# Eleven more edge spectra made in the node stage, and the spectral products in two instructions

### Which function is being tuned?

```python
# layer 1: max over incoming edges, then layer norm
e = relu((x[dst] - x[src]) @ theta_w.T + theta_b + x[src] @ phi_w.T + phi_b)
x = layernorm(x + segment_max(e, dst))            # nodes without edges: 0
# layer 2: circular correlation with the edge features
def ccorr(a, b):
    return irfft(conj(rfft(a)) * rfft(b), n=256)
msg = ccorr(x[src], edge_attr_256) @ w_in
agg = segment_sum(msg, dst) * deg_isqrt
h = agg + w_bias + ccorr(x, loop_rel) @ w_loop
x = layernorm(x + tanh(batchnorm(h)))
```

### What does the change do?

The node stage makes a spectrum on every fourth tile, 23 in all. Twelve go to `ahead_e` as before; the other eleven, for the edge tiles 1, 5, ..., 41, go through the SBUF tile `going` to `spectra` in HBM, and the convolution stage loads them in place of the edge features. In the convolution stage the edge transform has a PSUM tile of its own (`ps_e`), the products and their sum lie in SBUF (`prod`, `z`), and ScalarE writes two more copies of the node spectrum, halves exchanged and one of them scaled by `sig`, so that the products take two instructions and the sum one.

```diff
+        def edge_tile(i):
+            return 4 * (i // 2) + (3 if i % 2 == 0 else 1)
+        def stored(t):
+            return t > 0 and t % 4 == 1 and t // 4 < ET // 4 - 1
         def done_ahead(t):
-            return t % 4 == 3
+            return t % 4 == 3 or stored(t)
...
                 def copy_spectrum(w):
-                    i, k = divmod(w.t, 8)
-                    if k != 5 or i >= ET // 4:
+                    i, k = divmod(w.t - 5, 4)
+                    if k or not 0 <= i < MADE:
                         return
                     act.wait_ge(p_fe, i + 1)
-                    nc.scalar.activation(ahead_e[:, i, :, :], ps_x[:, w.slot(2), :, :], ACT.Copy).then_inc(p_fec, 1)
+                    if i % 2 == 0:
+                        dest = ahead_e[:, i // 2, :, :]
+                    else:
+                        need(act, p_sp, 16 * (i // 2))
+                        dest = going[:, :, :]
+                    nc.scalar.activation(dest, ps_x[:, w.slot(2), :, :], ACT.Copy).then_inc(p_fec, 1)
+                def store_spectrum(w):
...
+                    act.wait_ge(p_fec, i + 1)
+                    act.dma_start(spectra[i // 2:i // 2 + 1, :, :].rearrange("o p n -> (o p) n"),
+                                  going[:, :, :].rearrange("p c n -> p (c n)")).then_inc(p_sp, 16)
...
                 def dft_e(w):
                     if done_ahead(w.t):
                         return
                     pe.wait_ge(b_ef, (others(w.t) + 1) * 2)
+                    need(pe, b_prod, max([u + 1 for u in range(w.t) if not done_ahead(u)], default=0))
                     for of in range(2):
-                        need(pe, b_sc, (w.t - 1) * C + of + 1)
-                        transform(ps_z, fold_e[:, others(w.t) % 2, :, :], of).then_inc(b_fe, 1)
+                        mm = transform(ps_e[:, 0, :, :], fold_e[:, others(w.t) % 2, :, :], of)
+                    mm.then_inc(b_fe, 1)
...
                 def spectrum_x(w):
-                    nc.scalar.activation(fx[:, w.slot(2), :, :], ps_fx[:, :, :], ACT.Copy).then_inc(b_fxc, 1)
+                    s = w.slot(2)
+                    nc.scalar.activation(fx[:, s, 0, :, :], ps_fx[:, :, :], ACT.Copy).then_inc(b_fxc, 1)
+                    nc.scalar.activation(fx[:, s, 1, 0, :], ps_fx[:, 1, :], ACT.Copy)
+                    nc.scalar.activation(fx[:, s, 1, 1, :], ps_fx[:, 0, :], ACT.Copy, scale=sig[:, 0:1]).then_inc(b_fxc, 1)
...
                 def multiply(w):
-                    v.tensor_tensor(out=by_cos[:, :, :], in0=fx[:, s, :, :],
-                                    in1=cosines.broadcast_to([P, 2, TILE]), op=ALU.mult).then_inc(b_part, 1)
-                    v.tensor_tensor(out=ps_z[:, 0, :], in0=fx[:, s, 1, :], in1=sines, op=ALU.mult)
-                    v.scalar_tensor_tensor(out=ps_z[:, 1, :], in0=fx[:, s, 0, :], scalar=sig[:, 0:1],
-                                           in1=sines, op0=ALU.mult, op1=ALU.mult).then_inc(b_prod, 1)
+                    v.tensor_tensor(out=prod[:, 0:1, :, :], in0=fx[:, w.slot(2), 0:1, :, :], in1=spectrum,
+                                    op=ALU.mult)
+                    dve.wait_ge(b_fxc, (w.t + 1) * 2)
+                    v.tensor_tensor(out=prod[:, 1:2, :, :], in0=fx[:, w.slot(2), 1:2, :, :], in1=spectrum,
+                                    op=ALU.mult).then_inc(b_prod, 1)
                     dve.wait_ge(b_prod, w.t + 1)
-                    v.tensor_tensor(out=ps_z[:, :, :], in0=ps_z[:, :, :], in1=by_cos[:, :, :],
+                    need(dve, b_sc, w.t * C)
+                    v.tensor_tensor(out=z[:, :, :], in0=prod[:, :, 0, :], in1=prod[:, :, 1, :],
                                     op=ALU.add).then_inc(b_z, 1)
```

More of the change, by code:

```diff
@@ L108, in gnn_kernel @@
     x1 = nc.dram_tensor("x1", (N, D), F32, kind="Internal").ap()
+    spectra = nc.dram_tensor("spectra", (ET // 4 - 1, P, 2 * TILE), F32, kind="Internal").ap()
     h_t = nc.dram_tensor("h_t", (NT, P, C * TILE), F32, kind="Internal").ap()
@@ L535, in part @@
             return cols[:, c, :].rearrange("p (j n) -> p j n", j=J)[:, :, 0:n]
+        MADE = 2 * (ET // 4) - 1
+        def edge_tile(i):
+            return 4 * (i // 2) + (3 if i % 2 == 0 else 1)
+        def stored(t):
+            return t > 0 and t % 4 == 1 and t // 4 < ET // 4 - 1
         def done_ahead(t):
-            return t % 4 == 3
+            return t % 4 == 3 or stored(t)
         def others(t):
-            return t - t // 4
+            return sum(1 for u in range(t) if not done_ahead(u))
         def transform(dest, folded, of):
@@ L836, in gnn_kernel @@
         p_fec = sem("p_fec")
+        p_sp = sem("p_sp")
         mem = ExitStack()
@@ L849, in gnn_kernel @@
             fold_e = sb("p_fold_e", [P, 2, TILE], at=mem)
+            going = sb("going", [P, 2, TILE], at=mem)
             ps_x = ps("p_ps_x", [P, 2, C, TILE], mem)
@@ L868, in load @@
                     def load(w):
-                        i, k = divmod(w.t, 8)
-                        if k == 0 and i < ET // 4:
+                        i, k = divmod(w.t, 4)
+                        if k == 0 and i < MADE:
                             need(sp, p_ef, i)
-                            sp.dma_start(es[:, :, :], view[:, :, (4 * i + 3) * TILE:(4 * i + 4) * TILE]
-                                         ).then_inc(p_es, 16)
+                            e = edge_tile(i)
+                            sp.dma_start(es[:, :, :], view[:, :, e * TILE:(e + 1) * TILE]).then_inc(p_es, 16)
                     return load
@@ L913, in turn @@
                     n = TP if w.last else P
-                    need(pe, p_fec, min((w.t + 3) // 8, ET // 4))
+                    need(pe, p_fec, min((w.t - 1) // 4, MADE))
                     landed(pe, p_x, w)
@@ L930, in turn_early @@
                 def turn_early(w):
-                    if w.t % 8 != 5:
+                    if w.t % 4 != 1:
                         turn(w)
                 def turn_late(w):
-                    if w.t % 8 == 5:
+                    if w.t % 4 == 1:
                         turn(w)
@@ L958, in copy_spectrum @@
                 def copy_spectrum(w):
-                    i, k = divmod(w.t, 8)
-                    if k != 5 or i >= ET // 4:
+                    i, k = divmod(w.t - 5, 4)
+                    if k or not 0 <= i < MADE:
                         return
                     act.wait_ge(p_fe, i + 1)
-                    nc.scalar.activation(ahead_e[:, i, :, :], ps_x[:, w.slot(2), :, :], ACT.Copy).then_inc(p_fec, 1)
+                    if i % 2 == 0:
[5 more added lines that the diff above has]
+                def store_spectrum(w):
+                    i, k = divmod(w.t - 5, 4)
+                    if k or not 0 <= i < MADE or i % 2 == 0:
+                        return
+                    act.wait_ge(p_fec, i + 1)
+                    act.dma_start(spectra[i // 2:i // 2 + 1, :, :].rearrange("o p n -> (o p) n"),
+                                  going[:, :, :].rearrange("p c n -> p (c n)")).then_inc(p_sp, 16)
                 def root(w):
@@ L995, in root_last @@
                         root(w)
-                unrolled(NT, [(0, clear), (2, copy_spectrum), (2, copy_xt), (5, root_late), (7, store_x1),
+                unrolled(NT, [(0, clear), (2, copy_spectrum), (2, copy_xt), (2, store_spectrum), (5, root_late), (7, store_x1),
                               (6, normalise), (5, root_last)])
                 all_stored(act, p_st, NT)
+                act.wait_ge(p_sp, 16 * (MADE // 2))
             @block.vector
@@ L1006, in fold_edges @@
                 def fold_edges(w):
-                    i, k = divmod(w.t, 8)
-                    if k != 1 or i >= ET // 4:
+                    i, k = divmod(w.t, 4)
+                    if k != 3 or i >= MADE:
                         return
@@ L1107, in gnn_kernel @@
         b_fxc = sem("b_fxc")
-        b_part = sem("b_part")
         b_prod = sem("b_prod")
@@ L1120, in gnn_kernel @@
             fold_e = sb("fold_e", [P, 2, 2, TILE], at=mem)
-            fx = sb("fx", [P, 2, 2, TILE], at=mem)
-            by_cos = sb("by_cos", [P, 2, TILE], at=mem)
+            fx = sb("fx", [P, 2, 2, 2, TILE], at=mem)
+            prod = sb("prod", [P, 2, 2, TILE], at=mem)
+            z = sb("z", [P, 2, TILE], at=mem)
             zs = sb("zs", [P, 2, C, TILE], at=mem)
@@ L1127, in gnn_kernel @@
             ps_fx = ps("b_ps_fx", [P, 2, TILE], mem)
-            ps_z = ps("b_ps_z", [P, 2, TILE], mem)
+            ps_e = ps("b_ps_e", [P, 1, 2, TILE], mem)
             ps_m = ps("ps_m", [P, J, D], mem)
@@ L1142, in fold_edges @@
                     landed(pool, b_es, w, 2)
-                    need(pool, b_fe, (others(w.t) - 1) * 2)
+                    need(pool, b_fe, others(w.t) - 1)
                     for m, sign in ((0, ALU.add), (1, ALU.subtract)):
@@ L1160, in load @@
                                      ).then_inc(b_es[w.slot(4)], 16)
-                        if done_ahead(w.t):
```

(36 more changed lines are left out.)

### Where does the old version spend its time?

How to read it: one execution, slowest core, us unless ns; L and a number is a source line. 1 busy time by engine, 2 the same in 40 slices (tenths; PEclk the granted TensorE clock), 3 DMA queues, 4 the chain that set the end, 5 groups by cost and what they waited for, 6 DMA issues and landing times. The chain is left out here.

```text
span 2125.3 us, 32728 instructions
## 1 busy us (share of the span) xinstructions
PE 1791.4 (84%) x9434; PEld 1376.7 (65%) x9434; DVE 1732.6 (82%) x4117; ACT 1236.4 (58%) x2166; POOL 1458.7 (69%) x1555
## 2 busy tenths in 40 slices
PE   6999988998999995999999969999989986555554
PEld 4788877777777773555555557777777775444443
DVE  7999977888788886999999966676667677888887
ACT  3666658888788883323333324444444446888887
POOL 6777757777777776877777537777777773555455
PEclk9999999999999998999999989999999997555555
DMA  4777777877777774655555547666565655999998
GB/s 130 222 224 223 223 228 255 272 245 242 246 246 236 240 233 159 209 181 186 198 195 196 160 157 236 216 205 203 190 201 187 198 163 186 404 399 402 405 403 334
DMA packets 190653, 501.35 MB, mean 236 GB/s; under 512 B 39984, under 2 KB 64590, under 8 KB 190520
## 3 DMA queue, kind: packets, MB, share of 16 engines
q1 hardware_dynamic: 81116, 224.68, 32.1%
q10 hardware_dynamic: 52956, 187.69, 22.4%
q0 software_dynamic: 56448, 87.51, 15.4%
HBM read 379.54 MB, written 186.91 MB: 267 GB/s over the span
## 5 line engine op out<-in xcount | busy, mean ns | idle before, releaser
L486 POOL DMA_INDIRECT ag<-agg_rows,ptr x392 | 393.0, 1003 | 152.8 <-issue 118.8
L486 POOL DMA_INDIRECT mg<-max_rows,ptr x392 | 394.1, 1005 | 137.8 <-issue 113.0
L926 PE MATMUL p_ps_a<-w_dst,p_xt_sb 128*128 128x256 f32 x1568 | 363.3, 385 | 21.8 <-ACT p_xt_sb L955 21.6
L1397 PE MATMUL q_ps_h<-q_xt,w_h 128*128 128x512 f32 x1176 | 324.2, 411 | 51.6 <-DVE ag L1474 51.2
L926 PEld LDWEIGHTS p_ps_a<-w_dst,p_xt_sb 128*128 128x128 f32 x1568 | 292.9, 192 | 75.7 <-DVE res L1027 23.5
L1397 PEld LDWEIGHTS q_ps_h<-q_xt,w_h 128*128 128x128 f32 x1176 | 208.2, 191 | 101.9 <-issue 65.0
L486 POOL DMA_INDIRECT b_xs_sb<-x,src_cols x196 | 202.4, 1032 | 66.5 <-issue 51.5
L486 POOL DMA_INDIRECT xs<-in_x,src_cols x196 | 199.1, 1016 | 70.8 <-issue 58.9
L1474 DVE TENSOR_SCALAR ag<-ag,norm_node 128x256 f32<-128x256 f32 x392 | 120.4, 368 | 136.6 <-DMA ag<-agg_rows,ptr 136.6
L520 PE MATMUL ps_y<-ident,hs 128*128 128x128 f32 (+1 forms) x528 | 126.6, 421 | 103.2 <-ACT hs L1564 100.3
L978 ACT ACTIVATE yo<-res,nb,rs 128x256 f32<-128x256 f32 x390 | 201.7, 594 | 4.1 <-DVE nb L1049 3.8
(11 more groups left out here) (161 smaller groups left out, 3849.8 us busy)
## 6 DMA issues: line engine op xcount, KB each, us to landing
x_ring<-x SPq DMA_DIRECT2D x191, 512.0 KB, 6.0
p_x<-in_x SPq DMA_DIRECT2D x97, 512.0 KB, 4.6
x<-yo ACTq DMA_DIRECT2D x97, 512.0 KB, 3.3
out<-r_yo ACTq DMA_DIRECT2D x97, 512.0 KB, 6.7
h_t<-hs ACTq DMA_DIRECT2D x63, 512.0 KB, 3.0
hs<-h_t SPq DMA_DIRECT2D x63, 512.0 KB, 7.7
max_rows<-rows ACTq DMA_DIRECT2D x49, 512.0 KB, 3.2
agg_rows<-b_rows_sb ACTq DMA_DIRECT2D x49, 512.0 KB, 5.2
```

The source lines that it names most:

```text
L486: nc.gpsimd.indirect_dma_start(out=dest[:, w.slot(4), j, :], out_offset=None, in_=table, in_offset=bass.IndirectOffsetOnAxis(ap=cols[:, w. ...
L926: mm = nc.tensor.matmul(ps_a[0:n, w.slot(2), j, :], xt[:, w.slot(2), c, j * P:j * P + n], w_dst[:, c, :], start=(c == 0), stop=(c == C - 1))
L1397: nc.tensor.matmul(part(ps_h[:, s, :, :], m, n), w_h[kw][:, c, m * P:(m + 1) * P], part(xt[kx][:, s, :, :], c, n), start=(k + c == 0), sto ...
```

### What were the times without the change?

| | before |
|---|---|
| median of 3 runs | 2126.09 us |
| profiled execution | 2127.17 us |
| its span | 2125.3 us |
| PE (TensorE) busy | 1791.4 us, 84% |
| DVE (VectorE) busy | 1732.6 us, 82% |
| ACT (ScalarE) busy | 1236.4 us, 58% |
| POOL (GpSimd) busy | 1458.7 us, 69% |
| DMA | 501.35 MB, mean 236 GB/s |

### Faster or slower?

Change in run time: -0.48%.

The changed kernel takes 2118.69 us in the median of 20 runs (2105.69 to 2128.87); the kernel before takes 2126.56 us beside it, also in 20 (2122.69 to 2138.18). The ratio is 0.9952 with an interval of [0.9939, 0.9964], about 10 us faster (the medians themselves lie 7.9 us apart). The profiled execution, at 2108.77 us, is one of the faster ones, so its trace shows less of the cost than the median run has.

A forecast was written before the change was run, and what follows sets the result against it. TensorE and VectorE were taken to bound the convolution, GpSimd's gathers the node stage. 23 us gained less 5 us paid made 18 us: 2108 us, range 2094 to 2122, with 0.80 for faster by over 0.2%.

The forecast's parts named there:

- The convolution, forecast as 23 us: Convolution stage: a group of four tiles falls from 32.82 to 30.9 us, 1.9 us less, over 12 groups about 23 us.
- uneven tiles: Convolution stage: two full engines with uneven tiles do not mesh perfectly; 0.5 us a group is allowed for that.
- VectorE's work hardly moves: Convolution stage: two half products become one full one, sums and scans read SBUF; VectorE still needs about 30.32 us a group.
- All-SBUF products beside GpSimd: Convolution stage: products with all inputs in SBUF run slower beside GpSimd, so the stage gives only 20 us back.
- The forecast's other side: Transfers delay gathered rows, 33 us in all, and slower all-SBUF products leave 20 us gain: 2139 us; chance of slower 0.09.
- The node stage, forecast as 5 us: Node stage: 11 more folds, transforms, copies and stores are charged 5 us, since GpSimd's gathers set the pace.
- let the transforms hide under GpSimd's gathers: Node stage: the 11 added transforms, about 21 us of TensorE, mostly hide while gathers fill the whole 410 us.
- charged the loads and stores with delaying them: Node stage: each load and store of 512 KB delays gathers; with TensorE's little room, 5 us is charged.

### Why was the prediction right in direction and its gain 8 us too large?

**The main cause.** The median run is only 10 us faster, where 18 us were forecast, because the node stage lost its slack to the order of its work. The change folds an edge tile two node tiles ahead of its transform, where it had been four. The late fold holds TensorE (22.8 us of waits in 410 us of the stage) and the load of the next edge tile (the load queue waits 234.5 us for folds), and the loads of node rows stand behind that in the same queue. With the fold moved two tiles earlier and nothing else, the kernel takes 2109.60 us beside 2130.33, a ratio of 0.9901 instead of 0.9952: about 11 us from the order alone.

**The convolution, forecast as 23 us: right in kind, slightly too much.** The sum was that a group of four tiles falls from 32.82 us to 30.9, as TensorE is freed of a transform of 1.87 us and a wait of 0.60 us and so needs 30.35, VectorE needs 30.32, and 0.5 us were left for uneven tiles. The trace has a group at 30.53 us. That it comes so close is in part luck: TensorE needs less (30.53 less a wait of 0.57 us), VectorE needs less (four steps of 7.38 us are 29.5), and VectorE waits more than was allowed, 1.07 us. The sum also took the 1.9 us twelve times, though only eleven groups lose a transform; eleven times 1.92 and one wait of 0.60 us are 21.7 us. Over the eleven groups from tile 4 to tile 48 the node transforms start 32.97 us a group apart before (863.99 to 1226.67) and 30.84 us after (873.33 to 1212.56), which gives 23.5 us. The first four tiles take 3.2 us longer (836.39 to 873.33 after, 830.21 to 863.99 before), which the sum had no term for; 2.9 us are a sum and a scan of VectorE that were held beside GpSimd's folds. The stage gives 20.3 us. With the old node stage, which only stored spectra that it had, the same convolution runs at 2106.12 us beside 2130.33, in five runs 9 us apart.

**VectorE's work hardly moves: confirmed.** Its step from fold to fold goes from 7.58 to 7.38 us. The new products, with a PSUM tile for the transform alone and without the stored spectra, give 4.0 us of the stage; the removed spectra give the rest.

**All-SBUF products beside GpSimd: seen, and nearly free.** The forecast's other side had VectorE's products running slower beside GpSimd. Alone they do not: a product takes 1.22 us in the median with both inputs in SBUF and 1.21 us with one in PSUM. But in the changed kernel a sum of 1.23 us took 3.14 us once, two scans of 1.28 us took 2.22 and 2.32 us, and a product took 2.58 us, each started while GpSimd folded edge features; the four lose 5.2 us of the stage's 409, where the kernel before lost 1.2. With all 74 edge folds kept on GpSimd in place of 52, the new products without the stored spectra lost 16.6 us in this way. GpSimd is slowed in turn. In the convolution stage the edge folds on GpSimd go from 1272 to 1471 ns and a gather's issue from 1034 to 1129 ns in the mean. The Trainium skill, GPSIMD Engine Reference, Specifications, names such contention with VectorE instructions of two SBUF inputs; the rows agree with it. GpSimd had room in this stage, and past the first tiles no engine waits for its folds or gathers.

**The node stage, forecast as 5 us: the step that failed.** The trace of a faster execution shows 5.7 us, 3.6 of them behind the last gather, but the median run pays more: 10 us of net gain, against 20.3 us from the convolution and 3.8 us from the stages behind, leaves some 14 us. The new node stage with the old convolution takes 5.8 us more than before (ratio 1.0027) although 3.7 us of the last stages and 1.3 us of the convolution are saved in its trace: 11 us by that way. Both figures join a trace with a median, so they are estimates. The forecast named the wrong cost, too. It let the transforms hide under GpSimd's gathers and charged the loads and stores with delaying them. VectorE's waits for gathered rows in fact fell from 68.5 to 0.3 us, and the old node stage with eleven stores added took 527.0 us, where without them it took 525.7 to 527.5. For the work alone 5 us was not far off: with the fold two tiles earlier the node stage took 529.2 us, 3.4 more than before. What was overlooked is that the fold's new place closes a round of TensorE and VectorE of 21.04 us for four tiles, just the gathers' 21.05 us. None of the 22 rounds in either trace of this node stage is shorter, while with the fold moved rounds go down to 19.63 us. A late load of node rows then lengthens the round (22.29 us in the trace of a slower execution) and is not made up, which fits the 23 us by which the runs of the changed kernel lie apart. Whether the late transform or the late rows weigh more was not taken apart.

**A term that nobody forecast.** About 4 us come from the last stage, whose code is the same, and they come with any of the five changed programs. That part of the gain says nothing about spectra or products: it is luck for the forecast, and without it the median run would be some 6 us faster.

### What carries over to other kernels?

When work is moved into a stage that another engine paces, compare the length of the round that the new waits close with the pace, not the busy time of each engine: here each had room and the round had none. Put a producer as many steps ahead of its consumer as it was before the period was halved, and look at what stands behind a blocked transfer in the same queue. If runs scatter more after a change than before it, one trace is one draw, and a kernel with half of the change tells more than a second look at the whole.

### What did the runs show of the hardware that was not expected?

VectorE of the old program loses 0.27 us twelve times in the last stage, once in eight tiles (27.9 us), with no wait that the profile can name. The gaps stand 128 instructions of VectorE apart; an added HBM tensor leaves them in place, and each program with other numbers of instructions ahead is free of them. Folds on VectorE with both inputs in SBUF lengthen the gathers that GpSimd starts meanwhile: in the node stage after, 21 of the 23 gathers that start during a fold take 1.12 to 1.37 us, one at 574.25 takes 1.19, and none of the other 369 takes more than 1.1, not even those under way when a fold begins. There the gathers help to set the pace. In the other direction, four products, sums and scans of VectorE with all inputs in SBUF start in the changed kernel's convolution while GpSimd runs an edge fold; they take 2.22 to 3.14 us, where the median of their kind is 1.22 to 1.28. The 81 VectorE instructions with an input in PSUM that start during such a fold take no longer than others.
